# Unread matmuls in front of the waits of TensorE behind two attention loops

## The diff under test

Two tables name, for the steps k of `beside` that wait for VectorE, a count of matmuls. Behind the loop, in front of each `beside(NCH - 1, k)`, TensorE issues that many matmuls of 50x128 by 50x512 bf16 from Kt and Qt into the banks 0 to 5 of PSUM. Nobody reads their output. They wait for nothing and signal nothing. Behind the first loop (`rope` false) there are 68, behind the second 50.

```diff
--- before.py
+++ after.py
@@ -42,6 +42,8 @@
 PERIOD = QUADS * NT
 RSLOT = 3
 STEPS = 2 * NT
+WARM_FFN = {6: 12, 17: 14, 22: 2, 25: 1, 28: 3, 34: 14, 39: 2, 45: 20}
+WARM_ROPE = {6: 12, 18: 14, 24: 2, 30: 22}
 ZW = 1088
 NORM_EPS = 1e-6
 
@@ -1439,6 +1441,12 @@
                         elif k == 45:
                             counts(c)
 
+                def keep_warm(k):
+
+                    n = (WARM_ROPE if rope else WARM_FFN).get(k, 0)
+                    for j in range(n):
+                        nc.tensor.matmul(PS[:, j % 6, :], Kt[0:Q_ROWS, 0, 0:P], Qt[0:Q_ROWS, 0, 0, :], start=True, stop=True)
+
                 with pe.If(bound_is_large(pe, s)):
 
                     pe.wait_ge(s.v_ready, NCH)
@@ -1478,6 +1486,7 @@
                         scores(n + 1)
                 weigh(ITERS * NT - 1)
                 for k in range(PERIOD):
+                    keep_warm(k)
                     beside(NCH - 1, k)
 
             def routed(i):
```

## The program it belongs to

```python
x = x + 0.5 * L0_ffn(layernorm(x))     # 8 experts, every token through all, weight by gate > 0.3
x = x + L0_attn(layernorm(x))          # 16 heads of 8, q and k normalised
x = x + 0.5 * L0_ffn(layernorm(x))
x = x + 0.5 * L1_ffn(layernorm(x))     # top 4 groups of 8, top 4 experts of 32, capacity 320
x = x + L1_attn(layernorm(x))          # 16 heads of 8, rotary
x = x + 0.5 * L1_ffn(layernorm(x))
```

## The kernel as it stood

| | before |
|---|---|
| median of 3 runs | 1768.97 us (1768.81 to 1770.08) |
| profiled execution, time and span | 1760.18 us, 1758.2 us |
| granted TensorE clock, mean | 0.894 |
| TensorE matmul busy | 1381.1 us (79%) |
| ScalarE busy | 1100.4 us (63%) |
| VectorE busy | 652.5 us (37%) |
| GpSimd busy | 311.3 us (18%) |
| behind the first loop: last `weigh` ends, last `counts` begins | 632.03 us, 677.83 us |
| the same behind the second loop | 1499.67 us, 1529.09 us |

### One profiled run, no edit

One profiled execution on the slowest core, in us unless ns is written; L12 is line 12 of the kernel. 1 busy time (PEld: TensorE's weight loads), 2 busy tenths in 40 slices (PEclk: granted clock), 3 DMA queues, 4 the chain that ended last, 5 costly groups with the idle time before them and its releaser, 6 DMA issues.

```text
span 1758.2 us, 23282 instructions
## 1 busy us (share of the span) xinstructions
PE 1381.1 (79%) x8564; PEld 511.2 (29%) x8564; DVE 652.5 (37%) x1906; ACT 1100.4 (63%) x1401; POOL 311.3 (18%) x326
## 2 busy tenths in 40 slices
PE   5669999799799765888725699979979978489891
PEld 4221122122122123666513111211211211256660
DVE  6712134325325335333377021431431431633335
ACT  2459999799799731222203699979979979112220
POOL 0000000300300303355600000030030030045552
PEclk8779999899899876999957899989989989799996
DMA  6492000000000000454433900000000000025443
GB/s 231 130 234 66 1 1 1 26 1 1 26 1 1 18 1 10 112 140 140 121 109 75 231 23 1 1 26 1 1 24 2 1 16 3 2 67 147 137 127 129
DMA packets 99900, 104.77 MB, mean 60 GB/s; under 512 B 13706, under 2 KB 84440, under 8 KB 99553
## 3 DMA queue, kind: packets, MB, share of 16 engines
q1 hardware_dynamic: 89280, 88.11, 17.7%
q0 software_dynamic: 10240, 13.31, 2.2%
q10 hardware_dynamic: 288, 2.10, 0.3%
HBM read 65.35 MB, written 44.11 MB: 62 GB/s over the span
## 4 chain that ended last, share of the span: by engine, by line
ACT 39%; PE 30%; DVE 14%; issue 6%; another core or an unknown queue 4%; DMA 3%; SPq 1%; POOL 1%; POOLq 0%; DVEq 0%; ACTq 0%
ACT RB L1152 38%; PE PS L1351 7%; PE PS L1530 6%; PE PS L1340 5%; PE PS L1542 3%; DVE X L1023 2%; PE PS L1367 2%; DMA weighted_terms<-RB,DI 2%; PE PS L1519 1%; SPq L347 1%; PE PS L1492 1%; DMA Qt<-q_parts 1%; PE PS L1257 1%; PE PS L1502 1%
## 5 line engine op out<-in xcount | busy, mean ns | idle before, releaser
L1152 ACT ACTIVATE RB<-PS 128x1024 f32<-128x1024 f32 x1024 | 949.1, 1273 | 128.6 <-PE PS L1340 73.9
L1351 PE MATMUL PS<-RB,VQ 128*9 128x512 f32 x4096 | 554.8, 615 | 15.9 <-DVE RA L764 14.8
L1340 PE MATMUL PS<-Qt,Kt 50*128 50x512 bf16 x2048 | 385.2, 398 | 136.2 <-ACT RB L1152 43.0
L501 POOL DMA_INDIRECT expert_rows<-RA,gsl x128 | 125.2, 978 | 1252.0 <-DVE gsl L938 895.3
L1340 PEld LDWEIGHTS PS<-Qt,Kt 50*128 50x128 bf16 x2048 | 88.7, 93 | 664.4 <-ACT RB L1152 577.0
L764 DVE COPY RA<-PS 128x512 f32<-128x512 f32 x32 | 22.1, 691 | 519.0 <-PE PS L1351 518.8
L510 POOL DMA_INDIRECT weighted_terms<-RB,DI x192 | 183.2, 954 | 166.6 <-issue 110.6
L1530 PE MATMUL PS<-RB,WRING 128*128 128x320 f32 x512 | 157.8, 452 | 26.4 <-issue 12.9
L1177 ACT ACTIVATE RB<-PS 128x320 f32<-128x320 f32 x128 | 55.1, 437 | 128.4 <-PE PS L1530 86.3
L1530 PEld LDWEIGHTS PS<-RB,WRING 128*128 128x128 f32 x512 | 93.2, 192 | 64.4 <-issue 25.3
L1351 PEld LDWEIGHTS PS<-RB,VQ 128*9 128x9 f32 x4096 | 61.1, 88 | 168.4 <-issue 141.3
(11 more groups left out here) (227 smaller groups left out, 878.5 us busy)
## 6 DMA issues: line engine op xcount, KB each, us to landing
RB<-expert_rows SPq DMA_DIRECT2D x64, 204.0 KB
WRING<-in_L_ffn_wg_dram SPq DMA_DIRECT2D x64, 128.0 KB
WRING<-in_L_ffn_wu_dram SPq DMA_DIRECT2D x64, 128.0 KB
WRING<-in_L_ffn_wd_dram SPq DMA_DIRECT2D x64, 128.0 KB
RB<-weighted_terms SPq DMA_DIRECT2D x16, 512.0 KB, 7.1
expert_rows<-Z SPq DMA_DIRECT2D x1, 6528.0 KB, 19.9
Qt<-q_parts SPq DMA_DIRECT2D x32, 200.0 KB
Kt<-k_parts SPq DMA_DIRECT2D x32, 192.0 KB
```

What stands on the lines that cost most here:

```text
L501: nc.gpsimd.indirect_dma_start(XD, bass.IndirectOffsetOnAxis(srow[:, j:j + 1], 0), XNW[:, j // TOPK, :], None, bounds_check=ROWS - 1, oob_ ...
L1152: nc.scalar.activation(PR[:, n % PRING, :], PS[:, slot:slot + 2, :].rearrange("p a b -> p (a b)"), ACT.Exp).then_inc(s.exps, 1)
L1340: last = nc.tensor.matmul(PS[:, 2 * (n % RSLOT) + side, :], Kt[r0:r0 + Q_ROWS, 2 * q + p, P * kt:P * kt + P], Qt[r0:r0 + Q_ROWS, NCH * q + ...
L1351: last = nc.tensor.matmul(PS[32 * j:32 * j + VW, ACC, :], VQ[:, kt, 4 * (it % QUADS) + j, :], PR[:, (2 * m + j // 2) % PRING, CH * (j % 2) ...
```

## Expected

ScalarE bounds the loop; behind it TensorE counts whole. Gains of 2.5 and 2.2 us on wo plus 5.0 and 1.5 us make 11.2 us, less 1.7 us: 9.5 us, hence 1759.5 us, range 1756.0 to 1765.5.

## Measured

New time over old: 1.0026, so close to no change.

| | before | after |
|---|---|---|
| median of 34 runs each | 1766.04 us (1758.50 to 1770.30) | 1770.28 us (1763.32 to 1777.36) |
| ratio after to before, 95% interval | | 1.0026 (1.0016 to 1.0037) |
| profiled execution, span | 1758.2 us | 1766.2 us |
| granted TensorE clock, mean | 0.894 | 0.892 |
| last `weigh` ends to `counts` begins, first loop | 45.80 us | 47.59 us |

The kernel became slower by 0.26%, which is 4.6 us (2.8 to 6.5). The kernel before was timed again beside the new one, hence its other median. So the tails are compared by their own lengths. Both tails together grew by 1.79 + 1.87 = 3.66 us.

What follows compares the result with a forecast made beforehand.

Steps and rivals of the forecast that it cites:

- The path: Behind each attention loop ScalarE is idle, so a microsecond of TensorE counts whole and is handed on to GpSimd's scatter.
- pace of 0.978 us: GpSimd's scatter, which hangs on VectorE's gsl, then sets the pace with 0.978 us per issue.
- The price of an unread matmul (a filler): Behind both loops, each added unread matmul takes about 0.23 us at full clock, twice that at the lower level.
- the clock outlived more than that: Ahead of wo, 12 fillers leave 2.7 us idle; the clock had fallen only after about 3.2 us, so it survives.
- The sum of the gain: Full clock through both tails: 2.5 and 2.2 us on wo, 5.0 and 1.5 us on the rest, 11.2 us.
- The way to slower: The clock falls anyway, last 20 or 22 fillers outlast their waits, tails grow some 5 us, to 1774 us; slower: 0.04.

## Looking back

### Why the prediction was wrong

The forecast was 1759.5 us, 9.5 us faster than 1768.97; the kernel became 4.6 us slower (2.8 to 6.5). A tail is, below, the stretch behind a loop from its last weighing to the counts, the two matmuls from which VectorE counts the slots of the experts.

**Main cause.** The last unread matmuls ahead of the counts, 20 behind the first loop and 22 behind the second, ran at the lower clock level and took 8.71 and 9.56 us in waits that VectorE had ended after 6.87 us. The counts came 1.7 and 2.6 us later for it, and with them GpSimd's scatter, which waits for the counted slots. The multiplication by wo gave back 0.7 us behind the second loop and lost 0.2 behind the first. That is 3.7 us, and the two tails grew by 3.66. With the two last batches left out and all else kept, the tails were 0.5 us shorter than before. They ran at the lower level because the clock had fallen at the idle rest behind an earlier batch (at about 652.8 and 1519.8 us), and because matmuls that occupy 50 of TensorE's 128 rows did not bring it back: 8 us of them without a break left it at 0.50, where the same batch with 128 rows brought it back and 50 rows of that other tile did not. With 200 unread matmuls in place of 118, enough to fill the waits, the kernel was 12.0 us (6.9 to 17.1) slower than before with 50 rows in each and 6.7 us (3.2 to 10.4) faster with 128.

**The path: right, with one case open.** The prediction said that a microsecond of TensorE behind the loops counts whole and is handed on to the scatter. The tails grew by 3.66 us and the time by 4.6 (2.8 to 6.5). With all waits filled by 128-row matmuls the tails were 8.8 us shorter; behind them the matmuls by wsd, the next on the path, took 6.29 and 6.49 us where they had taken 5.44 and 5.37, because more of them ran at the lower level (behind the first loop the clock was at 0.50 from 700.8 to 707.6 us there, and before the change from 707.7 to 711.1), which costs 2.0 us; 6.8 us remain, and 6.7 were measured. That the two agree so closely is luck, since single executions differ by some microseconds elsewhere. (The scatter's issues follow one another at 1.28 us, 0.98 busy and 0.30 between them; the prediction's pace of 0.978 us is the busy part alone, and no term of its sum uses it.) TensorE before, and with all waits filled by 128-row matmuls, behind the scatter of the first loop:

```profile
707.19 5.44 PE L1502 MATMUL PS<-wsd,RA 128*128 128x128 f32 x32 [4.51 <-DVE X L973]
```

```profile
702.37 6.29 PE L1511 MATMUL PS<-wsd,RA 128*128 128x128 f32 x32 [3.62 <-DVE X L975]
```

**The price of an unread matmul (a filler): right.** 0.23 us at full clock (12 in 2.76 us), 0.43 at the lower level.

**The step that failed: "the clock outlived more than that".** The prediction took 12 fillers to start the clock's patience anew, so that the 2.7 us of idleness behind them would be survived, because before the change it had survived 3.2 us. The idle rest was 2.99 us, and in all three traces that put 12 matmuls of 50 rows there, six waits, wo ran mostly or partly at the lower level, 5.2 to 6.4 us against 3.84 at full clock. The clock fell 3.2 to 6.3 us behind the last weighing in these six waits, and 3.9 and 3.3 us before the change: 2.76 us of fillers moved the fall little or not at all in some waits and by no constant amount in the others. Two things would have had to be different. With the idle rest filled too (24 in place of 12), even 50 rows held the clock through wo, 3.84 us in all four such waits, in two traces. And with 128 rows in each filler a fallen clock came back during a batch (20 in 6.46 us against 8.71). Whether 128 rows alone help ahead of wo is not shown: with 12 of them and the idle rest, wo took 3.84 us behind the first loop and 5.17 behind the second.

**What was taken for granted.** That a busy TensorE is at full clock sooner or later; the sum of the gain has full clock everywhere. The Trainium skill, page "TensorE: Matmul & The Clock Gate", section "Part 1: The HAM clock gate", says that "the default state is throttled, and activity releases the throttle". For matmuls of 128 rows the traces here agree: a batch of 20 ran at 0.50 for its first 3.6 us and at a mean of 0.93 for its last 2.8. For 50 rows they do not: 8 us without a break (674 to 682 us of the profile after the change) left the clock at 0.50, and so did 10 us with all waits filled. The prediction could not read this from the profile before, where such matmuls stand only inside the loops, on either half of the rows in turn and between others of 128; it had no row for a stretch of 50-row matmuls alone, and should have said so.

**The sum of the gain: too large by a fifth.** For full clock throughout, 11.2 us had been worked out; with 128-row matmuls in all waits, which gave that clock, 8.8 us came. wo gave 2.4 and 2.1 us, nearly the 2.5 and 2.2 forecast. The rest was to give 5.0 and 1.5 us, by halving, and gave 3.4 and 0.8. Part does not scale: the matmuls and transposes behind wo in the first tail went from 10.7 to 6.2 us, not to 5.3. And the transposes ahead of the routing logits (1.12 to 0.66 us) are off the path: from their start to that of the logits it was 3.38 us in both kernels behind the first loop, since VectorE has its own chain of small operations to finish meanwhile.

**The way to slower: right, with too small a chance.** The prediction named fillers at the lower level that outlast the last wait and lengthen the tails by some 5 us together; 3.66 us in the tails and 4.6 us in the time were measured. Slower had been given 4%.

**Open.** How many rows are enough between 50 and 128 was not tried. Whether the chip looks at rows, or at something that goes with them, such as multiplications done, these runs do not tell. With 128 rows but the idle rests left, the tails were 5.4 us shorter and 1.8 us went behind them in the slower matmuls by wsd, yet the time did not change (0.9999, 0.9987 to 1.0011); where the remaining 1.3 us or more went is not known. In the one trace of that kernel the second loop took 526.3 us from its first exponential to its last weighing, where the seven other traces have 518.4 to 521.9; whether that belongs to the kernel or to that execution is not shown.

### What to carry to other kernels

Unread matmuls that are to keep TensorE's clock up should fill the array: here the same number in the same places, with next to no idle rest, made the kernel 0.68% slower with 50 rows and 0.38% faster with 128. With idle rests of about 3 us left, 128 rows gained nothing that could be measured (0.9999, 0.9987 to 1.0011). A batch must be sized for the wait at the lower clock or be sure of the upper one, since a filler that outlasts its wait stands in front of real work. Before relying on it, look in the trace for a stretch that has this kind of matmul alone, and read its granted clock.

### What the runs showed of the hardware

A TensorE that is busy without a break can stay at the lower of its two clock levels (0.50, 1.2 GHz): 8 us of 50-row bf16 matmuls behind one another after the change, 10 us with all waits filled, and there 36 us in all with real matmuls between them. The same batch with 128 rows was at 0.50 for its first 3.6 us and at a mean of 0.93 for its last 2.8. From the upper level (2.4 GHz) the clock also fell with 50-row fillers in the waits, just behind 4 us with 3.46 us busy, while with 128 rows in them it stayed at 1.00 through the same place with 2.92 and then 2.66 of 4 us busy. Busy time alone therefore did not predict the clock.
